# Bf16 tables of the experts' gate and up weights, built in memory between the two feed-forward layers

**Trace summary.** How to read it: one execution, slowest core, us unless ns; L and a number is a source line. 1 busy time by engine, 2 the same in 40 slices (tenths; PEclk the granted TensorE clock), 3 DMA queues, 4 the chain that set the end, 5 groups by cost and what they waited for, 6 DMA issues and landing times.

```text
span 2096.4 us, 26976 instructions; the slowest of 8 cores (1979.3 to 2096.4 us)
## 1 busy us (share of the span) xinstructions
PE 1643.1 (78%) x8501; PEld 748.3 (36%) x8501; DVE 793.4 (38%) x1442; ACT 556.9 (27%) x835; POOL 794.2 (38%) x798
## 2 busy tenths in 40 slices
PE   3775787887878899599978787569888778788875
PEld 1332343333433344234333343234333333343331
DVE  5762231212222237842347667323213113132343
ACT  1200233332333331223254420022332233333100
POOL 1044345545545526422000002634544444554252
PEclk9887899999999999799989899789989899999996
DMA  9647787889785789975300013599694948675998
GB/s 250 208 133 158 141 181 157 156 171 189 151 187 104 171 181 188 212 133 95 50 7 1 1 31 76 171 181 190 137 216 103 217 104 177 121 165 121 183 230 229
DMA packets 158968, 307.94 MB, mean 147 GB/s; under 512 B 63088, under 2 KB 63088, under 8 KB 158832
## 3 DMA queue, kind: packets, MB, share of 16 engines
q0 software_dynamic: 107392, 203.17, 53.7%
q1 hardware_dynamic: 38480, 79.45, 11.0%
q10 hardware_dynamic: 12960, 23.60, 4.0%
HBM read 734.08 MB, written 86.77 MB: 392 GB/s over the span
## 4 chain that ended last, share of the span: by engine, by line
PE 53%; DMA 14%; DVE 10%; issue 10%; another core or an unknown queue 7%; ACT 3%; POOL 1%; DVEq 1%; SPq 0%; ACTq 0%; POOLq 0%
PE pb L462 14%; PE pb L472 11%; DMA wst<-Wex,widx 7%; PE pb L514 7%; PE pb L501 6%; PE pb L532 5%; DMA x_sb<-yd,sidx 4%; DVE x_sb L994 3%; PE pb L596 3%; PE pb L561 2%; PE pb L482 2%; DMA x_sb<-x_in 1%; DMA wsh<-Wsh 1%; POOL wst L1108 1%
## 5 line engine op out<-in xcount | busy, mean ns | idle before, releaser
L1108 POOL DMA_INDIRECT wst<-Wex,widx x564 | 558.8, 991 | 727.2 <-DVE widx L869 163.2
L994 DVE SCALAR_TENSOR_TENSOR x_sb<-pb,wts,x_sb 128x512 f32<-128x512 f32 x512 | 355.5, 745 | 171.8 <-PE pb L514 98.9
L472 PE MATMUL pb<-wst,xt 128*128 128x512 bf16 x1504 | 361.6, 384 | 49.4 <-DMA wst<-Wex,widx 45.0
L462 PE MATMUL pb<-xnT,wsh 128*128 128x512 bf16 x1536 | 390.8, 401 | 5.0 <-DMA wsh<-Wsh 4.9
L620 ACT ACTIVATE sg<-pb 128x512 bf16<-128x512 f32 x222 | 132.4, 597 | 685.9 <-PE pb L462 348.4
L977 DVE TENSOR_TENSOR hs<-sg,pb 128x512 bf16<-128x512 bf16 x128 | 87.6, 685 | 519.5 <-PE pb L462 277.5
L514 PE MATMUL pb<-wsh,hs 128*128 128x512 bf16 x768 | 200.8, 383 | 70.5 <-DVE x_sb L994 45.6
L501 PE MATMUL pb<-wst,hT 128*128 128x512 bf16 x752 | 196.9, 400 | 53.0 <-ACT hT L637 37.7
L462 PEld LDWEIGHTS pb<-xnT,wsh 128*128 128x128 bf16 x1536 | 155.4, 103 | 197.3 <-issue 42.3
L472 PEld LDWEIGHTS pb<-wst,xt 128*128 128x128 bf16 x1504 | 142.4, 98 | 221.9 <-issue 74.4
L977 DVE TENSOR_TENSOR hr<-sg,pb 128x512 bf16<-128x512 bf16 x94 | 64.6, 687 | 374.6 <-PE pb L472 290.1
(11 more groups left out here) (160 smaller groups left out, 1127.5 us busy)
## 6 DMA issues: line engine op xcount, KB each, us to landing
yd<-yo SPq DMA_DIRECT2D x188, 256.0 KB
xr<-xg ACTq DMA_DIRECT2D x90, 256.0 KB
wsh<-Wsh POOLq DMA_DIRECT2D x36, 512.0 KB
xg<-wst SPq DMA_DIRECT2D x3, 3072.0 KB, 29.9
wst<-Wex,widx POOLq DMA_INDIRECT x564
x_sb<-x_in SPq DMA_DIRECT2D x16, 512.0 KB, 28.9
out<-x_sb SPq DMA_DIRECT2D x16, 512.0 KB, 9.6
wst<-Wsh POOLq DMA_DIRECT2D x12, 512.0 KB, 17.7
```

Source lines behind the costliest of these rows:

```text
L462: m = e.matmul(bank[:, :], sh_gu(u, part, kc, hc), xnT[:, kc, t * 512:t * 512 + 512], start=(kc == 0), stop=(kc == KC - 1))
L472: m = e.matmul(bank[:, :], xt[:, r % 2, kc, :], slab_w(st, part, kc), start=(kc == 0), stop=(kc == KC - 1))
L994: e.scalar_tensor_tensor(x_sb[:, j, half * 512:half * 512 + 512], pb[4 + BANK[s]][:, :], wts[:, 2, j:j + 1], x_sb[:, j, half * 512:half * ...
L1108: e.indirect_dma_start(wst[:, st * SLAB + part * 4096 + h * 2048: st * SLAB + part * 4096 + h * 2048 + 2048], None, Wex[part * 2 + h][:, : ...
```

**Timings so far.**

| what | value |
| --- | --- |
| timed runs, median (lowest to highest) | 2131.18 us (2090.21 to 2154.95) |
| profiled execution | 2097.92 us, span of its slowest core (core 3) 2096.4 us |
| spans of cores 0 to 3 | 2071.2, 2093.7, 2095.1, 2096.4 us |
| spans of cores 4 to 7 | 2013.6, 1979.3, 1979.4, 1992.2 us |
| core 3: TensorE, VectorE, ScalarE, GpSimd busy | 78%, 38%, 27%, 38% |
| core 3, 210 to 800 us (tiles of the first layer) | TensorE busy 493.99 us of 590, DMA share 0.79 |
| core 3, 1000 to 1250 us (attention, most of it) | TensorE busy 202.04 us of 250, DMA share 0.14, then 0.06 |
| core 3, 1340 to 1900 us (tiles of the second layer) | TensorE busy 449.74 us of 560, DMA share 0.77 |
| core 5, the same stretch | TensorE busy 502.32 us of 560, DMA share 0.84 |
| core 3, 2000 to 2096 us (last gathers and stores) | TensorE busy 58.73 us of 96, DMA share 0.96 |
| TensorE waiting for the shared units' buffer, whole run | 4.9 us |
| ScalarE's copy to `yo` idle before it, released by a DMA of unknown queue | 81.7 us |
| TensorE's last V projection starts, first query projection starts | 1035.03 us, 1037.30 us |

**Computes.**

```python
def ffn(x):                                   # x: 2048 x 1024 per core
    top-2 of softmax(x @ Wg.T), scores normalised # 16 experts
    y = sum over the 2 experts e of score * (silu(x @ Wge.T) * (x @ Wue.T)) @ Wde.T  # hidden 512
    shared = silu(x @ Wsg.T) * (x @ Wsu.T) @ Wsd.T                                   # hidden 2048
    return y + sigmoid(x @ Wsgate.T) * shared
x = x + 0.5 * ffn(layernorm(x))
x = x + linear_attention(layernorm(x))        # feature map elu + 1, Q, K, V, O of 1024 x 1024
x = x + 0.5 * ffn(layernorm(x))               # the same weights as the first ffn
```

**Modification.** The change does four things. It adds two tables in memory, 2048 rows of 4096 bf16 values each, one for gate and one for up. During attention GpSimd issues 32 memory-to-memory DMAs that cast the float32 weights into them (2 MB read, 1 MB written each; three in flight), and the second layer fetches gate and up from there, with one indirect DMA each in place of two; the down weights are fetched and cast as before. In both layers closing unit 6 moves from `wsh` to the third slab beside unit 7, and both are loaded once that slab's last tile is done. Loads of Wo and Wq and staging rows of the second norm change places to make room.

```diff
@@ -23,6 +23,8 @@
 NU = 8
 NR = 47
 NS = 3
+NCV = 2
+CVF = 3
 RPS = 16
 LN_EPS = 1e-5
 Z_EPS = 1e-6
@@ -224,6 +226,7 @@
     out = nc.dram_tensor("out", [T, D], F32, kind="ExternalOutput")
     xg = nc.dram_tensor("xg", [NR * 128, D], BF16)
     yd = nc.dram_tensor("yd", [NR * 128, D], F32)
+    Wcv = [nc.dram_tensor(f"Wcv{i}", [NEXP * 128, 4096], BF16) for i in range(NCV)]
 
     with ExitStack() as ctx:
         def sb(name, shape, dtype=F32):
@@ -272,7 +275,7 @@
             return wst[:, b:b + 512]
 
         def sh_base(u):
-            return (wst, 30720) if u in (1, NU - 1) else (wsh, 0)
+            return {1: (wst, 30720), NU - 2: (wst, 24576), NU - 1: (wst, 30720)}.get(u, (wsh, 0))
 
         def sh_part(u, part):
             a, b = sh_base(u)
@@ -290,8 +293,9 @@
 
         def xn_slot(n, j):
 
-            if n == 1 and j >= 10:
-                return wst[:, 24576 + (j - 10) * 1024:24576 + (j - 10) * 1024 + 1024]
+            if n == 1 and not 6 <= j < 10:
+                j = j if j < 6 else j - 10
+                return wst[:, 18432 + j * 1024:18432 + j * 1024 + 1024]
             if j < 6:
                 return wst[:, 24576 + j * 1024:24576 + j * 1024 + 1024]
             if j < 10:
@@ -353,6 +357,7 @@
         d_sl = [[[sem(f"d_sl{s}{p}{h}") for h in range(2)] for p in range(3)] for s in range(NS)]
         d_sh = [sem(f"d_sh{p}") for p in range(3)]
         d_s1 = [sem(f"d_s1{p}") for p in range(3)]
+        d_s2 = [sem(f"d_s2{p}") for p in range(3)]
         d_wk, d_wv, d_wq, d_wo = sem("d_wk"), sem("d_wv"), sem("d_wq"), sem("d_wo")
 
         def freed(step):
@@ -376,7 +381,9 @@
         def sh_sem(f, u):
             if u in (1, NU - 1):
                 return d_s1, 16 * (2 * f + (1 if u == 1 else 2))
-            return d_sh, 16 * (f * (NU - 2) + max(u, 1))
+            if u == NU - 2:
+                return d_s2, 16 * (f + 1)
+            return d_sh, 16 * (f * (NU - 3) + max(u, 1))
 
 
         def st_no(f, i):
@@ -465,7 +472,7 @@
                         i = unit[1]
                         st = i // RPS
                         r = f * NR + RIDX[i]
-                        for h in range(2):
+                        for h in range(1 if f and part < NCV else 2):
                             q.wait_ge(d_sl[st][part][h], 16 * (st_no(f, i) + 1))
                         q.wait_ge(s_xe, r + 1)
                         for kc in range(KC):
@@ -494,7 +501,7 @@
                     st = i // RPS
                     r = NUM[("T", f, i)]
                     q.wait_ge(s_ht, r + 1)
-                    for h in range(2):
+                    for h in range(1 if f and NCV > 2 else 2):
                         q.wait_ge(d_sl[st][2][h], 16 * (st_no(f, i) + 1))
                     q.wait_ge(*freed(s))
                     for kc in range(4):
@@ -1088,10 +1095,11 @@
                 if u == 0 and f == 1:
 
                     q.wait_ge(s_kv, NJ)
-                if u == NU - 1:
+                if u == NU - 2:
+
                     q.wait_ge(s_ro, NUM[("ro", f, NR - 1, 1)] + 1)
                 for p in range(3):
-                    if 2 <= u < NU - 1:
+                    if 2 <= u < NU - 2:
                         prev = u - 1 if u > 2 else 0
                         if p < 2:
                             q.wait_ge(s_up, unum(f, ("S", prev, NT - 1), 1) + 1)
@@ -1103,6 +1111,13 @@
 
                 st = i // RPS
                 for part in parts:
+                    if f == 1 and part < NCV:
+
+                        if halves != (0,):
+                            e.indirect_dma_start(
+                                slab(st, part), None, Wcv[part][:, :], bass.IndirectOffsetOnAxis(widx[:, i:i + 1], 0),
+                                bounds_check=r_exp, oob_is_err=False).then_inc(d_sl[st][part][0], 16)
+                        continue
                     for h in halves:
                         d = d_sl[st][part][h]
                         e.indirect_dma_start(
@@ -1123,6 +1138,13 @@
                         e.indirect_dma_start(x_sb[:, 4 * t + jj, :], None, yd[:, :],
                                              bass.IndirectOffsetOnAxis(sidx[:, w, 4 * t + jj:4 * t + jj + 1], 0),
                                              bounds_check=r_row, oob_is_err=True, compute_op=ALU.add).then_inc(d_ac[jj], 16)
+
+            def cast(a, b):
+
+                for n in range(a, b):
+                    part, h, rows = n // 16, n // 8 % 2, slice(n % 8 * 256, n % 8 * 256 + 256)
+                    q.wait_ge(d_cv[n % CVF], 16 * (n // CVF))
+                    e.dma_start(Wcv[part][rows, h * 2048:h * 2048 + 2048], Wex[part * 2 + h][rows, :]).then_inc(d_cv[n % CVF], 16)
 
             r_exp, r_row, r_one = e.to_reg(NEXP * 128 - 1), e.to_reg(NR * 128 - 1), e.to_reg(0)
 
@@ -1151,8 +1173,9 @@
 
             for f in range(2):
                 if f == 1:
-                    sh_load(1, 0)
                     sh_load(1, 1)
+                    for c in range(CVF):
+                        q.wait_ge(d_cv[c], 16 * len(range(c, 16 * NCV, CVF)))
                 q.wait_ge(s_tab, f * TAB_N + TAB_W)
                 st_load(f, 0, (0, 1))
 
@@ -1193,9 +1216,11 @@
                             q.wait_ge(s_up, unum(f, unit) + 1)
                             st_load(f, i + 1, (0, 1))
                             held = i
-                    elif 2 <= unit[1] < NU - 2 and unit[2] == NT - 1:
+                        if i == NR - 1:
+                            sh_load(f, NU - 2)
+                            sh_load(f, NU - 1)
+                    elif 2 <= unit[1] < NU - 3 and unit[2] == NT - 1:
                         sh_load(f, unit[1] + 1)
-                sh_load(f, NU - 1)
                 gather(f, 0)
                 if f == 0:
                     def att_load(o, w, d):
@@ -1211,8 +1236,8 @@
                     e.dma_start(bk_sb[:, :], bk_r[:, :]).then_inc(d_bk, 16)
                     gather(0, 3)
                     att_load(8192, Wv, d_wv)
-                    att_load(16384, Wq, d_wq)
                     q.wait_ge(s_so, FFN_SO)
+                    att_load(24576, Wo, d_wo)
                     e.memset(zrow, 0.0).then_inc(s_vone, 1)
                     e.dma_start(bv_b[:, :], bv_r[:, :].to_broadcast([128, D])).then_inc(d_bv, 16)
                     for k in range(2):
@@ -1224,9 +1249,12 @@
                         q.wait_ge(d_bo[j % 4], 16 * (j // 4))
                         e.indirect_dma_start(x_sb[:, j, :], None, bo_r[:, :], bass.IndirectOffsetOnAxis(zidx[:, 0:1], 0),
                                              bounds_check=r_one, oob_is_err=True, compute_op=ALU.add).then_inc(d_bo[j % 4], 16)
-                        if j == 7:
-                            q.wait_ge(s_n, 32)
-                            att_load(24576, Wo, d_wo)
+                    cast(0, 8)
+                    q.wait_ge(s_n, 32)
+                    att_load(16384, Wq, d_wq)
+                    cast(8, 20)
+                    sh_load(1, 0)
+                    cast(20, 16 * NCV)
                 else:
                     for t in range(1, NT):
                         gather(1, t)
@@ -1282,6 +1310,7 @@
         d_bk, d_bv, d_wg = sem("d_bk"), sem("d_bv"), sem("d_wg")
         d_bo = [sem(f"d_bo{k}") for k in range(4)]
         d_z = sem("d_z")
+        d_cv = [sem(f"d_cv{c}") for c in range(CVF)]
         block.tensor(pe)
         block.scalar(act)
         block.vector(dve)
```

**After the run.** The kernel now needs 4.6% less time.

The changed kernel takes 2003.07 us (median of 5 runs, 1987.85 to 2113.19) against 2131.18 us (2084.03 to 2165.85). The ratio is 0.9538, with a 95% interval of 0.9488 to 0.9589, so it is 4.6% faster. The ratio leaves disturbed runs out, the medians don't, which is why they differ by more.

What follows compares the result with a forecast made beforehand. The prediction took TensorE to set the pace in the second layer's tiles, held up by crowded DMA engines. Its terms, 50 + 10 - 10 = 50 us off 2120 us, gave 2070 us, range 2010 to 2135.

Steps and rivals of the forecast that it cites:

- 80 to 100 us of full DMA use: Second layer's tiles: of some 240 us full DMA use by gate and up, 80 to 100 us goes with half the bytes.
- 50 us on TensorE: Second layer's tiles, core 3: most of 32.7 us of expert-weight waits and half the remaining gap to core 5, about 50 us.
- half of the gap to the faster die: Second layer's tiles: half of what remains of core 3's gap to core 5, whose span is 117 us shorter.
- crowded DMA engines: Read from TensorE's 32.7 us weight and 24.1 us hT waits, and ScalarE's 81.7 us before yo over the whole run.
- my sum: 50 us from the tiles plus 10 from unit 6, less 10 for Wq: 50 us off 2120 us.
- 170 GB/s: Casts during attention: 33.5 MB written at this rate, taking 197 us.
- The start: Attention: GpSimd free for casts from 993 us, probably from 950 as the hold-up by Wo goes.
- The room: Attention: casts fit before the first table fetch, due at 1288 us, with 100 to 140 us to spare.
- The way I gave for a slower kernel: Casts at half rate take 394 us, hold GpSimd's first fetch 90 us and Wq 40: about 2190 us; slower by over 2%, 0.17.
- 10 us for Wq: Attention: Wq behind eight casts lands near the first query projection, at 1037 us; charged 10 us.
- 5 us in each layer: Closing unit 6 no longer waits for a buffer: 5 us saved in each layer, 10 us in the sum.

**Why the direction was right and the size was not.**

**The main cause.** The change is 4.6% faster because the expert tiles of the second layer take 472 to 487 us in place of 577 to 585 us on cores 0 to 3, the slower die before, and 457 to 467 us in place of 525 to 551 us on the other. It takes two things together: the gate and up fetches read half the bytes, and they are two indirect DMAs per tile in place of four. Averages over cores 0 to 3, all with the casts in place: 580 us with four DMAs and float32, 554 us with two DMAs and float32, 554 us with four DMAs and bf16, 480 us with both. Each alone gives 26 us, both give 100 us. Two empty indirect DMAs per tile, added to the change, put that die back to 558 us on average, while GpSimd kept busy as long with fills left it at 479 us. On the other die only the bytes count: 532 us with neither, 535 us with two float32 DMAs, 464 us with the change, 475 us with the change and Wq loaded first, and 477 us with the change and the empty DMAs.

The two dies had swapped roles in the profile of the change: cores 4 to 7 were slower in the first layer there. That doesn't make the 480 us: with Wq loaded ahead of the casts, and with the fills, cores 0 to 3 were the slower die in the first layer as before, and their second layer's tiles took 482 and 479 us on average.

From the slowest core before (core 3) to the slowest after (core 4), the second layer's tiles are 122 us shorter and the closing stretch behind them 12 us (on core 4 itself it was 129 us before and 128 us after). The first layer's tiles, whose fetches are unchanged, were 31 us longer on that core, and the way from the first K projection to the second layer's tiles 15 us longer. With 6 us from the rest that is the 95 us between the two spans.

**Why each alone gives little on that die.** TensorE there is held by two things at once. One is weights that land late: 33 to 46 us of waits per core before. The other is ScalarE, which stood for 109 to 116 us of the second layer's tiles in waits that no recorded event ends, while TensorE waited 28 to 43 us for the transposed hidden values that ScalarE delivers. That the one makes the other is not shown, but with the unnamed waits at 0 to 14 us on that die these waits of TensorE are at most 5 us. With two float32 DMAs per tile those waits fell to 6 to 61 us, but TensorE now waited up to 80 us (67.4 + 12.2) for weights. With four bf16 DMAs the weights came in time, but the waits stayed at 123 to 145 us. Part of the gain is clock: the same matmuls took 475.12 us at a mean granted clock of 0.93 before (one core, idle for 105 of 580 us) and 450.64 us at 0.98 after (another core, idle for 20 of 471 us), so of 109 us between these two cores 85 us are idle time and 24 us the matmuls.

**The forecast of the tiles' gain: mechanism half right, size half.** I had expected half the bytes to take 80 to 100 us of full DMA use off the second layer. Measured on one core: 332 to 251 us, 81 us. That step held. From it I had concluded 50 us on TensorE, as most of the outright waits and half of the gap to the faster die; this is the step that failed. The tiles gained 100 us on cores 0 to 3 (581 to 480 us on average) and 73 us on cores 4 to 7 (536 to 464 us), so it was more than a closed gap: the die that I had taken for the goal gained as well. I had taken the slower die's wait for the transposed hidden values, and ScalarE's 81.7 us of waits before its output copies, as signs of crowded DMA engines that hold up the output stores. Crowding alone doesn't make them: with half the bytes in as many DMAs the queue's full use was 240 us on one core, as low as with the change, and the waits stayed. The number of indirect DMAs had no term in my sum. With half the bytes alone the tiles gained 26 us there, so the 50 us would have been too much for the mechanism I gave. That the direction came out right owes as much to the halved number of DMAs, which the change brought along.

**The casts: a wrong rate, little harm.** I had them write at 170 GB/s, the rate of the casting fetches into on-chip memory, and so take 197 us. Measured on the slowest core: 116 GB/s written with the DMA engines full, and 314 us from the first to the last issue. A difference between the two is that here the writes go to memory too: 116 written and 232 read are 348 GB/s, and the fetches' 170 written come from 340 GB/s read. So one limit on bytes read and written together would fit both; no run separates it. By the Trainium skill, "DMA: Bandwidth & Descriptors", section Specifications, a core has about 358 GB/s of memory bandwidth when it shares it with its neighbour; both sums of this trace lie just below.

The start was as forecast. I had expected GpSimd free some 40 us earlier once the load of Wo no longer holds up the bias adds. Before, the last of them was issued 95 to 101 us after the first K projection; with the change the first cast was issued 51 to 65 us after it. The room was not: I had 100 to 140 us to spare, and the last cast was issued only 33 to 47 us before the first table fetch, which waited for VectorE's indices, while a cast took about 28 us to land. The way I gave for a slower kernel, casts at half the rate that then hold up the second layer by 90 us, did not come about: the rate fell by a third only. My sum had no term for the casts apart from the delay of Wq. With the tables written and unread, the way from the first K projection to the second layer's tiles was 7 to 22 us longer than without casts, 15 us on average.

**Wq.** I had charged 10 us for Wq behind eight casts. TensorE waited 27.5 us for it on the slowest core and 2 to 20 us on the others, 13 us on average. But with Wq loaded first, the way from the first K projection to the first tile was no shorter (465 to 484 us, against 463 to 485 us with the casts in the old order and the tables unread), since the shared weights behind the casts then came late and made TensorE wait 12 to 23 us on seven cores. The two are one cost, 15 us on average where I had 10; on the slowest core of the change that way took 497 us, against at most 472 us without casts.

**Unit 6.** I had counted 5 us in each layer for the closing unit that no longer waits for its buffer. That was miscounted: the trace of before has one such wait of 4.9 us on that core, in the second layer, and none in the first. And it did not go: with the new places alone TensorE waited 5.8 us for shared weights there, and the closing stretch was 117 to 133 us, before 118 to 130 us. The term should have been nothing in place of 10 us.

**What stays open.** The event that ends ScalarE's unnamed waits is not in the trace. The waits come with the number of indirect DMAs per tile, even of empty ones, and with about 41,000 packets of the indirect queue in those tiles in place of 28,000. Whether it is the DMAs, their small packets for skipped rows, or their completions that count, wasn't separated. The length of the fetched rows is not it, since the empty DMAs left that as it was. Nor is it known why mostly one die has them; the other die's tiles had as many packets (about 41,700 before). In the profile of the change, cores 4 to 7 have them in the first layer (104 to 127 us), where six DMAs per tile are as before, and cores 0 to 3 hardly (0 to 41 us); in all the other profiles it is cores 0 to 3. Each of the variants was profiled once, so how far such averages move from one execution to the next is known only from what repeats: the second layer's tiles of cores 0 to 3 averaged 581, 581 and 580 us in three kernels with four float32 fetches, and 480, 482 and 479 us in three with two bf16 fetches.

**What to carry to other kernels.**

Count indirect DMAs as well as their bytes: a fetch whose rows are all skipped is not free, and with three streams of tiles two of them per tile cost one die some 78 us in 47 tiles. Where two limits hold the same engine, try both remedies together before dropping either, since each alone showed a quarter of the gain. For weights that are read again later in the kernel, a cast into memory during a stage whose DMA engines idle paid for itself: it cost 7 to 22 us here. For an estimate of its rate, add the bytes read and written: 348 GB/s for the casts and 340 GB/s for the casting fetches, where the bytes written alone gave 116 and 170.

**What the runs showed of the hardware.**

- Empty indirect DMAs disturb engines that never wait for them. With two more of them per tile, ScalarE's waits without a recorded releaser in the second layer's tiles were 119 to 138 us on the cores of one die (0 to 49 us with fills in place of the empty DMAs), and 0 on the other.
- A casting copy from memory to memory ran at about 116 GB/s written, a casting fetch into on-chip memory at 160 to 173 GB/s, and the mix of bf16 and casting fetches of the change at 231 to 242 GB/s, each per core at full use of its 16 DMA engines and with eight cores at work.
- The mean granted clock was 0.93 in tiles in which TensorE was idle for 105 of 580 us, and 0.98 where it was idle for 20 of 471 us. A busy TensorE is not enough for it: with four bf16 fetches per tile one core had 0.86 in tiles with 24 of 533 us idle.
